# A factorization machine's matmul loop rolled to one third of a chunk, with register addresses for x and the weights

## The diff under test

TensorE's loop becomes an outer loop of 8 with an inner loop of 12 parts. A part is four tiles (a third of a chunk). Its 32 matmuls take the addresses of x and of the weights from registers computed from the inner loop's counter; for this the four weight buffers become slices of one tensor. TensorE waits per part on two counters: `w_parts`, which VectorE raises by three when a chunk's weights are ready, and `parts_in`, which ScalarE raises after it has seen x land, by three for a whole chunk and by one for a part. TensorE itself no longer waits on the DMA's semaphores in this loop. The last two chunks each come in three transfers of four tiles, where before only the last chunk was cut, in two. VectorE's checks wait per part in these two chunks.

```diff
--- before.py
+++ after.py
@@ -43,8 +43,11 @@
 X_WORDS = GROUP * BATCH
 V_WORDS = GROUP * VB
 
-PART_SUBS = 4
-PART_WORDS = PART_SUBS * CHUNK * BATCH
+PART_SUBS = 2
+PARTS = SUBS // PART_SUBS
+PART_TILES = PART_SUBS * CHUNK
+PART_WORDS = PART_TILES * BATCH
+PARTED = 2
 
 
 
@@ -100,7 +103,9 @@
         x_tail = sb("x_tail", [P, TAIL * BATCH], BF16)
         v_first = sb("v_first", [P, AHEAD * V_WORDS + TAIL * VB], F32)
         v_in = [sb(f"v_in{s}", [P, V_GROUP * V_WORDS], F32) for s in range(V_SLOTS)]
-        w_bf = [sb(f"w_bf{s}", [P, GROUP, WCOLS], BF16) for s in range(W_SLOTS)]
+        w_all = sb("w_all", [P, W_SLOTS * GROUP * WCOLS], BF16)
+        w_bf = [w_all[:, s * GROUP * WCOLS:(s + 1) * GROUP * WCOLS].rearrange("p (j w) -> p j w", w=WCOLS)
+                for s in range(W_SLOTS)]
         w_bf_tail = sb("w_bf_tail", [P, TAIL, WCOLS], BF16)
         v_sq = sb("v_sq", [P, GROUP, F], F32)
         v_rest = sb("v_rest", [P, GROUP, F], F32)
@@ -131,16 +136,17 @@
         y_wide = ctx.enter_context(nc.psum_tensor("y_wide", [P, BANK], F32))
 
         x_landed = [sem(f"x_landed{s}") for s in range(SLOTS)]
-        last_part_landed = sem("last_part_landed")
-
-        second_part_in = sem("second_part_in")
+        part_landed = [[sem(f"part_landed{i}_{k}") for k in range(1, PARTS)] for i in range(PARTED)]
+
+        parts_in = sem("parts_in")
         v_landed = [sem(f"v_landed{s}") for s in range(V_SLOTS)]
         piece_landed = [sem(f"piece_landed{i}") for i in range(len(PIECES))]
         v_first_landed = sem("v_first_landed")
         g_landed = sem("g_landed")
         constants_set = sem("constants_set")
         prep_step = sem("prep_step")
-        w_ready = sem("w_ready")
+
+        w_parts = sem("w_parts")
         tail_prep_step = sem("tail_prep_step")
         w_tail_ready = sem("w_tail_ready")
 
@@ -233,7 +239,7 @@
                 n = min(V_GROUP, CHUNKS - first) * V_WORDS
 
                 if t >= V_SLOTS:
-                    pool.wait_ge(w_ready, first - V_GROUP)
+                    pool.wait_ge(w_parts, (first - V_GROUP) * PARTS)
                 pool.dma_start(v_in[t % V_SLOTS][:, 0:n], v_groups[t, :, 0:n]).then_inc(v_landed[t % V_SLOTS], 16)
 
 
@@ -242,11 +248,12 @@
                 if c >= SLOTS:
                     pool.wait_ge(step_summed, (c - SLOTS + 1) * SUBS + 1)
                     pool.wait_ge(x_checked, (c - SLOTS + 1) * SUBS + 1)
-                if c < CHUNKS - 1:
+                if c < CHUNKS - PARTED:
                     pool.dma_start(x_bf[s][:, :], x_main[c, :, :]).then_inc(x_landed[s], 16)
                 else:
-                    pool.dma_start(x_bf[s][:, 0:PART_WORDS], x_main[c, :, 0:PART_WORDS]).then_inc(x_landed[s], 16)
-                    pool.dma_start(x_bf[s][:, PART_WORDS:], x_main[c, :, PART_WORDS:]).then_inc(last_part_landed, 16)
+                    for k, landed in enumerate([x_landed[s]] + part_landed[c - CHUNKS + PARTED]):
+                        at = slice(k * PART_WORDS, (k + 1) * PART_WORDS)
+                        pool.dma_start(x_bf[s][:, at], x_main[c, :, at]).then_inc(landed, 16)
                 if c % V_GROUP == 0 and c + AHEAD < CHUNKS:
                     load_v(c // V_GROUP)
             pool.wait_ge(constants_set, CONSTANTS)
@@ -270,10 +277,17 @@
                                      accum_out=square_sums[0:rows, i:i + 1]).then_inc(piece_squared, 1)
 
             act.wait_ge(constants_set, CONSTANTS)
-            nc.scalar.activation(act_warm[:, :], ones[:, :], ACT.Square).then_inc(second_part_in, CHUNKS - 1)
-            act.wait_ge(last_part_landed, 16)
-            act.wait_ge(second_part_in, CHUNKS - 1)
-            nc.scalar.activation(act_warm[:, :], ones[:, :], ACT.Square).then_inc(second_part_in, 1)
+
+            for c in range(CHUNKS):
+                act.wait_ge(x_landed[c % SLOTS], (c // SLOTS + 1) * 16)
+                if c:
+                    act.wait_ge(parts_in, c * PARTS)
+                whole = c < CHUNKS - PARTED
+                nc.scalar.activation(act_warm[:, :], ones[:, :], ACT.Square).then_inc(parts_in, PARTS if whole else 1)
+                for k in range(1, 1 if whole else PARTS):
+                    act.wait_ge(part_landed[c - CHUNKS + PARTED][k - 1], 16)
+                    act.wait_ge(parts_in, c * PARTS + k)
+                    nc.scalar.activation(act_warm[:, :], ones[:, :], ACT.Square).then_inc(parts_in, 1)
             for i, (of, first, n) in enumerate(SQUARED):
                 sum_squares(i, of, first, n)
 
@@ -290,7 +304,7 @@
 
         @block.vector
         def _(dve):
-            def split(v, w, n, step, base, ready):
+            def split(v, w, n, step, base, ready, by):
                 v = v.rearrange("p (j f) -> p j f", f=VB)
                 hi, mid, lo = (w[:, 0:n, q * PART:q * PART + F] for q in range(NPARTS))
                 c_hi, c_mid, c_lo = (w[:, 0:n, q * PART + F] for q in range(NPARTS))
@@ -315,14 +329,14 @@
                 dve.wait_ge(step, base + 9)
                 nc.vector.tensor_copy(c_mid, c_rest[:, 0:n]).then_inc(step, 1)
                 dve.wait_ge(step, base + 10)
-                nc.vector.tensor_tensor(c_lo, c_rest[:, 0:n], c_mid, ALU.subtract).then_inc(ready, 1)
+                nc.vector.tensor_tensor(c_lo, c_rest[:, 0:n], c_mid, ALU.subtract).then_inc(ready, by)
 
             def check(body, s, k, last):
                 done = (body * BODY + s) * SUBS + k
                 if k == 0:
                     dve.wait_ge(x_landed[s % SLOTS], (body * (BODY // SLOTS) + s // SLOTS + 1) * 16)
-                if last and s == BODY - 1 and k == PART_SUBS:
-                    dve.wait_ge(last_part_landed, 16)
+                if last and s >= BODY - PARTED and k and k % PART_SUBS == 0:
+                    dve.wait_ge(part_landed[s - BODY + PARTED][k // PART_SUBS - 1], 16)
                 dve.wait_ge(x_checked, done + 1)
                 nc.vector.tensor_tensor(top_bits[:, :], top_bits[:, :], x_sub(s % SLOTS, k).bitcast(U16),
                                         ALU.max).then_inc(x_checked, 1)
@@ -334,7 +348,7 @@
 
                 dve.wait_ge(step_summed, c * SUBS + 1)
                 v = v_in[s // V_GROUP][:, s % V_GROUP * V_WORDS:(s % V_GROUP + 1) * V_WORDS]
-                split(v, w_bf[(s + AHEAD) % W_SLOTS], GROUP, prep_step, (c + AHEAD) * PREP_STEPS, w_ready)
+                split(v, w_bf[(s + AHEAD) % W_SLOTS], GROUP, prep_step, (c + AHEAD) * PREP_STEPS, w_parts, PARTS)
 
             def body_steps(body, last=False):
                 for s in range(BODY):
@@ -359,8 +373,8 @@
                 nc.vector.memset(x_tail[G_ROW:G_ROW + 1, end_cols(h)], 1.0).then_inc(constants_set, 1)
             dve.wait_ge(v_first_landed, 16)
             for c in range(AHEAD):
-                split(v_first[:, c * V_WORDS:(c + 1) * V_WORDS], w_bf[c], GROUP, prep_step, c * PREP_STEPS, w_ready)
-            split(v_first[:, AHEAD * V_WORDS:], w_bf_tail, TAIL, tail_prep_step, 0, w_tail_ready)
+                split(v_first[:, c * V_WORDS:(c + 1) * V_WORDS], w_bf[c], GROUP, prep_step, c * PREP_STEPS, w_parts, PARTS)
+            split(v_first[:, AHEAD * V_WORDS:], w_bf_tail, TAIL, tail_prep_step, 0, w_tail_ready, 1)
             with dve.Fori(0, BODIES - 1) as body:
                 body_steps(body)
             body_steps(BODIES - 1, last=True)
@@ -456,15 +470,15 @@
                 mm = nc.tensor.matmul(acc[:, k, :], zeros[:, 0:P], zeros[:, :], start=True, stop=False, skip_group_check=True)
             mm.then_inc(step_summed, 1)
             with pe.Fori(0, CHUNKS // SLOTS) as body:
-                for s in range(SLOTS):
-                    pe.wait_ge(w_ready, body * SLOTS + s + 1)
-                    pe.wait_ge(x_landed[s], (body + 1) * 16)
-                    for k in range(SUBS):
-                        if k == PART_SUBS:
-                            pe.wait_ge(second_part_in, body * SLOTS + s + 1)
-                        for j in range(CHUNK):
-                            mm = multiply_tile(x_sub(s, k)[:, j * BATCH:(j + 1) * BATCH], w_bf[s][:, k * CHUNK + j, :], range(COLS))
-                        mm.then_inc(step_summed, 1)
+                with pe.Fori(0, SLOTS * PARTS) as k:
+                    pe.wait_ge(w_parts, body * (SLOTS * PARTS) + k + 1)
+                    pe.wait_ge(parts_in, body * (SLOTS * PARTS) + k + 1)
+                    for t in range(PART_TILES):
+                        x = x_all[:, bass.ds(k * PART_WORDS + t * BATCH, BATCH)]
+                        w = w_all[:, bass.ds(k * (PART_TILES * WCOLS) + t * WCOLS, WCOLS)]
+                        mm = multiply_tile(x, w, range(COLS))
+                        if t % CHUNK == CHUNK - 1:
+                            mm.then_inc(step_summed, 1)
             pe.wait_ge(w_tail_ready, 1)
             for i, (t, n, rows, lo, cols, at) in enumerate(PIECES):
                 pe.wait_ge(piece_landed[i], 16)
```

## The program it belongs to

```python
def reference(r_x, L0_rec_V, L0_rec_bias, L0_rec_g_bias):
    # x (1024, 50000) int32, drawn as 0 or 1; V (50000, 64) f32; bias (50000, 1) f32; g_bias () f32
    xf = x.astype(V.dtype)
    xv = xf @ V
    sum_sq = jnp.sum(xv * xv, axis=-1)
    sq_sum = xf @ jnp.sum(V * V, axis=-1)
    second_order = 0.5 * (sum_sq - sq_sum)
    linear = g_bias + xf @ bias
    return linear + second_order[:, None]
```

## The kernel as it stood

| What | Value |
| --- | --- |
| Time, median of 3 runs | 513.53 us (513.38 to 514.19) |
| Time of the profiled execution | 513.67 us |
| Its span in the trace | 511.8 us |
| TensorE matmul busy | 332.0 us (65%) |
| VectorE busy | 420.8 us (82%) |
| ScalarE busy | 7.9 us (2%) |
| Mean granted TensorE clock | 0.848 |
| DMA, mean rate of what was written | 226 GB/s |

### Profiler output for the unedited kernel

The page is one execution under the profiler, slowest core; times in us unless marked ns, Lnnn a source line. Parts: engine busy times, 40 slices in busy tenths (PEclk is TensorE's granted clock), DMA queues, the critical chain, the costliest instruction groups (busy, mean ns, idle before and its releaser), DMA issues.

```text
span 511.8 us, 7549 instructions
## 1 busy us (share of the span) xinstructions
PE 332.0 (65%) x3133; PEld 312.9 (61%) x3133; DVE 420.8 (82%) x587; ACT 7.9 (2%) x13; POOL 29.7 (6%) x58
## 2 busy tenths in 40 slices
PE   1447766466864658756467764667756568665786
PEld 0347766466764647756466764667755568655786
DVE  8999978788787879878789787879878789787887
ACT  1000000000000000000000000000000000000004
POOL 2000100000000000100000000000000000030000
PEclk9988878799787888878799787888787997878899
DMA  9999999999999999999999999999999999999995
GB/s 234 247 215 212 249 215 248 215 246 216 215 249 217 247 215 216 250 225 247 215 240 225 219 251 215 247 215 215 247 215 249 215 220 242 217 247 217 211 212 113
DMA packets 7974, 115.49 MB, mean 226 GB/s; under 512 B 1024, under 2 KB 1184, under 8 KB 3744
## 3 DMA queue, kind: packets, MB, share of 16 engines
q0 software_dynamic: 7680, 114.38, 99.1%
q1 hardware_dynamic: 288, 1.04, 0.6%
HBM read 217.81 MB, written 0.00 MB: 426 GB/s over the span
## 4 chain that ended last, share of the span: by engine, by line
DMA 56%; PE 20%; issue 15%; another core or an unknown queue 5%; DVE 3%; POOL 1%; POOLq 0%; DVEq 0%
DMA x_all<-x_main 56%; PE acc L451 20%; DVE top_bits L327 1%; POOL x_all L246 1%; POOL v_in L237 1%; DVE xv L380 0%; DVE top_bits L376 0%; DVE top_bits L370 0%; DVE y_sb L388 0%; DVE xv L386 0%; DVE top_of_row L400 0%; DVE row_wide L410 0%; POOLq L244 0%; DVE row_wide L404 0%
## 5 line engine op out<-in xcount | busy, mean ns | idle before, releaser
L451 PE MATMUL acc<-w_bf,x_all 128*128 128x198 bf16 x3072 | 324.9, 277 | 165.8 <-DMA x_all<-x_main 165.8
L451 PEld LDWEIGHTS acc<-w_bf,x_all 128*128 128x128 bf16 x3072 | 307.7, 110 | 183.6 <-issue 125.2
L327 DVE TENSOR_TENSOR top_bits<-top_bits,x_all 128x2048 uint16<-128x2048 uint16 x192 | 235.1, 1225 | 82.0 <-DMA x_all<-x_main 76.3
L303 DVE TENSOR_REDUCE v_sum<-v_sq 128x12 f32<-128x768 f32 (+1 forms) x33 | 30.9, 936 | 0.0
L310 DVE TENSOR_TENSOR w_bf<-v_rest,w_bf 128x768 bf16<-128x768 f32 x32 | 30.7, 959 | 0.0
L301 DVE TENSOR_TENSOR v_rest<-v_in,w_bf 128x768 f32<-128x768 f32 x30 | 28.5, 951 | 0.0
L299 DVE TENSOR_TENSOR v_sq<-v_in 128x768 f32<-128x768 f32 x30 | 28.5, 951 | 0.0
L246 POOL DMA_DIRECT2D x_all<-x_main x31 | 17.4, 561 | 170.0 <-PE acc L451 140.7
L237 POOL DMA_DIRECT2D v_in<-v_groups x15 | 8.0, 532 | 239.1 <-DVE w_bf L318 239.1
L305 DVE CAST w_bf<-v_rest 128x768 bf16<-128x768 f32 x32 | 17.8, 555 | 0.0
L298 DVE CAST w_bf<-v_in 128x768 bf16<-128x768 f32 x30 | 16.6, 554 | 0.0
(11 more groups left out here) (45 smaller groups left out, 32.7 us busy)
## 6 DMA issues: line engine op xcount, KB each, us to landing
x_all<-x_main POOLq DMA_DIRECT2D x31, 3072.0 KB, 49.1
v_in<-v_groups POOLq DMA_DIRECT2D x15, 780.0 KB, 34.0
x_all<-x_main POOLq DMA_DIRECT2D x1, 2048.0 KB, 45.1
x_all<-x_main POOLq DMA_DIRECT2D x1, 1024.0 KB, 49.4
v_first<-v_start SPq DMA_DIRECT2D x1, 1007.5 KB, 4.9
x_tail<-x_lead POOLq DMA_DIRECT2D x1, 512.0 KB, 51.1
x_tail<-x_mid POOLq DMA_DIRECT2D x1, 512.0 KB, 53.1
x_tail<-x_mid POOLq DMA_DIRECT2D x2, 256.0 KB, 54.0
```

The lines of the kernel that those rows point to most:

```text
L303: nc.vector.reduce_sum(v_sum[:, 0:n], sq, AX_X).then_inc(step, 1)
L327: nc.vector.tensor_tensor(top_bits[:, :], top_bits[:, :], x_sub(s % SLOTS, k).bitcast(U16), ALU.max).then_inc(x_checked, 1)
L451: mm = nc.tensor.matmul(block_of(q), x[:, n * P:(n + 1) * P], w, start=False, stop=False, skip_group_check=True)
```

## Expected

The prediction took the DMA stream of x to bound the kernel. Effects in the loop body, at the end and from three extra transfers summed to 0, within 0.3 us: 513.6 us expected, between 512.5 and 515.8.

## Timing with the edit

New time over old: 1.0212, so slower.

The kernel takes 524.71 us after the change (524.44 to 524.80, 5 runs) against 513.59 us before in the same comparison: a ratio of 1.0212 with a 95% interval of 1.0201 to 1.0223. It is slower by 11.1 us. The profiled execution took 524.45 us with a span of 522.6 us, 10.8 us more than before.

What follows compares the result with a forecast made beforehand.

Steps and rivals of the forecast that it cites:

- The DMA stream sets the time, and TensorE's slack hides what it does in the body: Loop body: x lands every 15.5 us per chunk, TensorE needs 8.4 to 11.2 us, so 4 to 7 us are spare.
- The change is free unless a matmul costs over 161 ns: TensorE's loop: added work reaches the stream only if a matmul costs over 161 ns (15.5 us / 96).
- Register arithmetic between matmuls adds nothing: TensorE's loop: register arithmetic between matmuls was listed as added work that doesn't reach the stream; TensorE's chunk ends about 501.9 us.
- A milder cost of 140 to 160 ns would lengthen only the last part, by 1 to 2 us: End of TensorE's loop: matmuls of 140 to 160 ns would only lengthen the last part, by 1 to 2 us.
- Landing counts, more waits and three more transfers are free: Loop and last chunks: one ScalarE hop per chunk, 0.20 us, doesn't reach the stream; three extra transfers cost nothing visible.
- Behind the last pieces nothing changes: Kernel's end: x_mid releases VectorE at 504.02 and TensorE at 503.97 us as before; from there nothing changes.
- The strongest counter-case: Whole loop: register addressing doubles the quick matmul to 174 ns, TensorE bounds at 16.7 us a chunk, about 565 us; slower overall 0.24.

## Review

### Why the prediction was wrong

The main cause is this: with register addresses a fused register instruction of 46 ns stands ahead of each matmul, matmuls start every 132 ns on average instead of 85, and with 0.54 us at each turn of the loop a part of four tiles takes 4.88 us. The last two chunks of x land at the same pace, one part every (498.75 - 469.58) / 6 = 4.86 us. So when the last x has landed TensorE still has three parts to do, and nothing hides them. With the inner loop unrolled and constant addresses put back, and the landing counts, the waits per part and the transfers kept, the kernel took 513.73 us (ratio 1.0003 to the kernel before, 0.9994 to 1.0013) instead of 524.71 us. With the loop kept and one register instruction for eight matmuls (all eight reading the same block of x) it took 514.47 us, in one run.

The account closes. TensorE ended its last chunk 3.63 us after ScalarE saw the last x in the kernel before (502.66 - 499.03) and 14.75 us after it in the changed one (513.50 - 498.75); x came 0.28 us earlier. 14.75 - 3.63 - 0.28 = 10.84 us, and the span grew by 10.8. That the work behind the last chunk took as long as before is chance, as the last step below shows.

- **The DMA stream sets the time, and TensorE's slack hides what it does in the body.** Right for the body. The last x landed no later than before. With register addresses in the first 28 chunks and constant ones in the last four the kernel took 513.86 us.
- **The change is free unless a matmul costs over 161 ns.** Wrong in size. That divided the mean interval of a chunk, 15.5 us, by 96 matmuls, and the last chunks land faster than the mean: chunks 29 and 30 were 14.5 us apart already in the kernel before (470.09 to 484.59), and in the changed one the last two, in parts, took 29.17 us. 14.6 us over 96 is 152 ns, which is what the change costs with its loop turns (14.64 / 96).
- **Register arithmetic between matmuls adds nothing.** This step failed first: it was not priced at all. The forecast had TensorE end its last chunk at 501.9 us, with matmuls as fast as before; it ended at 513.50 us. (For the kernel before, the forecast had 502.4 us; its trace has 502.66.)
- **A milder cost of 140 to 160 ns would lengthen only the last part, by 1 to 2 us.** This step failed most. The cost per matmul, loop turns included, was 152 ns, inside that band, and it took 10.8 us. The forecast counted the part that is being worked on when x ends, and not the backlog. Chunk 29 lands whole, which gives TensorE three parts at once; from then on parts come as fast as they are done, so the three never shrink, and the finer cut of chunks 30 and 31 can't help an engine that is behind. A loop turn per chunk instead of per part confirms the count: it shortened each of the last three chunks by 0.8 us and the time by 2.7 us (521.98 us).
- **Landing counts, more waits and three more transfers are free.** Right where TensorE has slack: 1.0003 of the time before with all of them kept and constant addresses. In the backlog of the rolled loop a wait per part isn't free: with a loop turn per chunk, each wait inside the chunk left the weight loads idle for 0.26 us.
- **Behind the last pieces nothing changes.** Right as a duration, by chance: VectorE's last sum starts at 520.32 us instead of 509.49, and the store is issued at 520.77 instead of 509.94, both 10.83 us later. What bounds this end is not the same. Before, both engines waited for a piece of the tail (x_mid), VectorE until 504.02 us. In the changed kernel the pieces had landed before TensorE came to them, it did the tail's 56 matmuls in one go, and VectorE's first sum waited 11.15 us for it:

```profile
513.83 4.95 PE L465 MATMUL acc<-w_bf_tail,x_tail 128*128 128x198 bf16 x56 [0.33 <-issue]
516.93 1.03 DVE L394 TENSOR_REDUCE xv<-acc 128x130 f32<-128x390 f32 x2 [11.15 <-PE acc L465]
```

The strongest counter-case named in the forecast, an engine that bounds the whole loop at 565 us, was the wrong one: it needs 16.7 us a chunk, and 14.64 were enough to lose 2%.

### What to carry to other kernels

An engine with slack in the steady state can still set the end. Compare its time per piece with the landing interval of the last pieces, not of the average one, and count how many pieces stand before it when the last one lands. Before rolling a loop of matmuls, count the register instructions per matmul: one ahead of each cost 46 ns per matmul on average here, while one for eight was hidden. A loop can be rolled for the bulk and unrolled for the last few steps: here that had the bulk's 28 chunks for free.

### What the runs showed of the hardware

A register instruction ahead of every matmul lengthened the mean time from start to start from 85 to 132 ns, although a weight load of about 96 ns and a matmul of about 250 ns overlap on the engine itself. Four such instructions of 74 ns among 32 matmuls added nothing (2.90 us a part against 2.89).

The single records of the trace suggest why. In the changed kernel's last parts the weight load starts 95 ns after its register instruction, the matmul 6 to 7 ns after the load, and the next register instruction 23 ns after the matmul: 124 ns, one after the other. This reads as if the sequencer's pace, and not the matmul's, set the interval. With one register instruction for eight matmuls the sequencer ran ahead: the branch behind the part that began at 489.81 us ran at 491.13, 1.6 us before that part ended. In the changed kernel the branch behind the part at 504.30 ran at 508.48, after that part's last matmul had started (508.36). No run varied the number between one and eight.

In the kernel before, 85 ns for a moving size of 198 columns lies between the two values that the Trainium skill has for pairs of weight load and matmul (TensorE: Matmul & The Clock Gate, section Back-to-back issue gap): about 81 ns at 128 columns and 131 at 512, set by both operations.

A turn of the inner loop shows on TensorE's sequencer as these rows of the changed kernel (loop line, ns as min, median, max):

```profile
L473 PEldq FUSED_REGOPS  x96: 110/110/115, 10.4 to 508.7; - x96
L473 PEldq ALU_OP  x96: 36/36/42, 26.1 to 513.3; - x96
L473 PEldq COMPARE_BRANCH  x96: 76/208/229, 26.2 to 513.4; - x96
```

Together they are about 0.35 us of the 0.80 us from the start of a part's last matmul to the next part's first (0.26 us of that matmul and the gap of 0.54). The compare-and-branch took 208 ns in the median; the Trainium skill (Advanced Engine Details and Errata, section Control Flow Timing) has about 108 ns, and the measurement decides here.

The granted clock rose from a mean of 0.848 to 0.956 with the change, and the kernel was slower: the last three parts ran at 1.00 and still took 4.34 us each. The part at 470.06 took the same 4.34 us with 0.67 granted in its stretch (0.50 in its first 2.8 us; 1.00 is the higher of the clock's two levels, 2.4 GHz, and 0.50 the lower, 1.2 GHz). So the clock didn't set the length of these parts.
